# Softmax quotients of the first cross attention: from VectorE's reciprocal to logarithm and exponential on ScalarE and a product on GpSimd

**Profiler page.** One profiled execution on the slowest core, in us unless ns is written; L12 is line 12 of the kernel. 1 busy time (PEld: TensorE's weight loads), 2 busy tenths in 40 slices (PEclk: granted clock), 3 DMA queues, 4 the chain that ended last, 5 costly groups with the idle time before them and its releaser, 6 DMA issues. The chain is left out here.

```text
span 1489.1 us, 31607 instructions
## 1 busy us (share of the span) xinstructions
PE 1129.3 (76%) x12236; PEld 830.5 (56%) x12236; DVE 767.6 (52%) x2116; ACT 513.8 (35%) x1005; POOL 612.5 (41%) x793
## 2 busy tenths in 40 slices
PE   8998578878757369999893469999999995316740
PEld 3454455666546235566552458888888894214530
DVE  1444667898868842222225664455544553571214
ACT  1221545556322024444441222345544443003410
POOL 0000345565633235555552152435544522035864
PEclk7999798999965579999997685899988897656875
DMA  9000120010001001111113210010011101001234
GB/s 390 2 1 1 48 72 23 23 44 2 2 8 43 7 18 38 39 38 40 35 37 102 99 60 2 2 37 22 18 37 37 37 17 30 0 1 32 41 34 120
DMA packets 42352, 60.92 MB, mean 41 GB/s; under 512 B 5329, under 2 KB 34516, under 8 KB 40800
## 3 DMA queue, kind: packets, MB, share of 16 engines
q1 hardware_dynamic: 31968, 45.78, 9.0%
q0 software_dynamic: 10240, 13.12, 4.3%
HBM read 44.21 MB, written 15.20 MB: 40 GB/s over the span
## 5 line engine op out<-in xcount | busy, mean ns | idle before, releaser
L950 DVE TENSOR_REDUCE x_peak<-ps 128x4 f32<-128x308 f32 x256 | 113.1, 474 | 144.5 <-PE ps L866 141.6
L865 PE MATMUL ps<-x_kB,x_qT 32*128 32x256 f32 x512 | 157.7, 476 | 6.8 <-POOL x_kB L1119 3.7
L149 POOL TENSOR_SCALAR veps<-mv 128x4 f32<-128x4 f32 x64 | 14.7, 229 | 312.9 <-DVE mv L144 312.8
L695 POOL TENSOR_TENSOR x_d<-x_r,x_m 128x648 f32<-128x648 f32 x64 | 105.5, 1650 | 86.9 <-DVE x_m L558 85.8
L884 PE MATMUL ps<-x_qT,x_kB 32*128 32x128 f32 (+1 forms) x1280 | 139.5, 334 | 1.5 <-ACT x_mT L1087 1.2
L1582 POOL DMA_INDIRECT moe_y<-tile_y,rt_dst x72 | 73.0, 1014 | 97.2 <-DVE tile_y L1564 96.9
L884 PEld LDWEIGHTS ps<-x_qT,x_kB 32*128 32x128 f32 (+1 forms) x1280 | 110.7, 203 | 2.4 <-issue 1.4
L1557 DVE TENSOR_TENSOR tile_h<-tile_g,ps 128x512 f32<-128x512 f32 x72 | 49.5, 687 | 115.0 <-PE ps L1501 115.0
L1059 ACT ACTIVATE x_pT<-ps 128x512 f32<-128x512 f32 x128 | 76.5, 597 | 89.9 <-PE ps L887 86.8
L866 PEld LDWEIGHTS ps<-x_kB,x_qT 32*128 32x128 f32 x512 | 104.3, 216 | 3.1
L309 DVE TENSOR_TENSOR ret_aT<-ps,decay_T 128x512 f32<-128x512 f32 x64 | 44.2, 691 | 92.0 <-PE ps L246 91.7
(11 more groups left out here) (352 smaller groups left out, 2834.7 us busy)
## 6 DMA issues: line engine op xcount, KB each, us to landing
x_ctx<-ctx_win SPq DMA_DIRECT2D x8, 768.0 KB, 4.3
x_ctx<-ctx_rep SPq DMA_DIRECT2D x8, 720.0 KB, 5.2
moe_y<-moe_y SPq DMA_DIRECT2D x16, 256.0 KB, 3.2
expert_w<-w_T SPq DMA_DIRECT2D x3, 1024.0 KB, 7.1
x_T_sb<-x_T SPq DMA_DIRECT2D x2, 1024.0 KB, 7.9
x_tok_sb<-x_tok SPq DMA_DIRECT2D x1, 2048.0 KB, 14.3
expert_w<-gate_T SPq DMA_DIRECT2D x1, 2048.0 KB, 19.5
expert_w<-up_T SPq DMA_DIRECT2D x1, 2048.0 KB, 23.6
```

What stands on the lines that cost most here:

```text
L695: e.tensor_tensor(c_d[:, u % 2, :, :, 0:WIN], windows(u), c_m[:, u % 2, :].unsqueeze(1).unsqueeze(3).broadcast_to([P, 3, 8, WIN]), ALU.sub ...
L865: e.matmul(to[:, :, 0:64].rearrange("p j (t k) -> p j t k", t=2), q_g, first, start=True, stop=True)
L950: e.tensor_reduce(a_peak[:, b % 2, g, 4 * att:4 * att + 4], ps[:, QUERY_BANKS[u % 3], 0:4 * SK].rearrange("p (j k) -> p j k", j=4), AX.X, ...
```

**Timings so far.**

| | us |
|---|---|
| median of 3 runs | 1480.76 (1474.94 to 1489.95) |
| profiled execution | 1491.13, span 1489.1 |
| busy in the span: PE, PEld | 1129.3, 830.5 |
| busy in the span: DVE, ACT, POOL | 767.6, 513.8, 612.5 |
| DMA | 60.92 MB, mean 41 GB/s |

**Reference program.**

```python
q = decoder_output @ wq_w + wq_b          # k, v: from encoder_output
score = einsum('bhqd,bhkd->bhqk', q, k) / sqrt(KEY_SIZE)
score = score * mask
score = where(score == 0, -1e9, score)
alignment = softmax(score, axis=-1)       # the sums and quotients of this line
context = einsum('bhqk,bhkd->bhqd', alignment, v)
heads = context.reshape(b, -1, H * KEY_SIZE) @ wo_w + wo_b
x = layernorm(x + heads)
```

**Patch.** Where before each pair of batches had a reciprocal and a product on DVE, ACT now copies contexts and sums from bank 6 to SBUF per pair. Once per group ACT takes the logarithm of the sums and the exponential of its negative, POOL multiplies, and ACT adds the bias, over 512 columns. The output projection and its follow-up (`add_up`, `norm_shift`) move from the third to the fourth batch of the next group, `normalized` from the fourth batch to the first of the group after, and the loop has one more step. The stage of the memory layer takes over this stage's semaphores and counts on from where they stood; its instructions stay the same.

```diff
         def jobs7(b):
             G, i = divmod(b, GB)
-            jobs = ((("q", G + 1), ("k", G + 1)), (("V0", G + 1), ("V1", G + 1)), (("out", G - 1), ("V2", G + 1)),
-                    (("renew", G - 2), None))[i]
+            jobs = ((("q", G + 1), ("k", G + 1)), (("V0", G + 1), ("V1", G + 1)), (("V2", G + 1), None),
+                    (("out", G - 1), ("renew", G - 2)))[i]
...
 # x0_vector
-            def inverse_sums(m):
-                e.wait_ge(X.val_full, 2 * m + 2)
-                e.reciprocal(c_over[:, :, :], pair_of_sums(m)[:, :, 1, :]).then_inc(X.raw, 1)
-
-            def contexts(m):
...
-                e.tensor_tensor(c_raw[:, m % 2, :, :], pair_of_sums(m)[:, :, 0, :], c_over[:, :, :],
-                                ALU.mult).then_inc(X.val_free, 1)
...
-                if i == 2 and 0 <= G - 1 < NG:
+                if i == 3 and 0 <= G - 1 < NG:
                     add_up(G - 1)
...
 # x0_scalar
+            def sums_in(m):
+                G, half = divmod(m, 2)
+                e.wait_ge(X.val_full, 2 * m + 2)
+                if G >= 2:
+                    e.wait_ge(X.raw, G - 1)
+                e.copy(c_sums[:, G % 2, :, 2 * half:2 * half + 2, :],
+                       ps[:, 6, :].rearrange("p (b t q) -> p t b q", b=2, t=2)).then_inc(X.val_free, 1)
+
+            def inverse_sums(G):
+                e.wait_ge(X.val_free, 2 * G + 2)
+                if G:
+                    e.wait_ge(X.raw, G)
+                e.activation(c_over[:, :], c_sums[:, G % 2, 1, :, :].rearrange("p b q -> p (b q)"),
+                             ACT.Ln).then_inc(X.over, 1)
+                e.wait_ge(X.over, 2 * G + 1)
+                e.activation(c_over[:, :], c_over[:, :], ACT.Exp, scale=-1.0).then_inc(X.over, 1)
+
+            def contexts(G):
+                e.wait_ge(X.raw, G + 1)
...
+                e.activation(c_cT[:, G % 2, :], c_raw[:, G % 2, :], ACT.Identity,
+                             bias=col("xv_b")).then_inc(X.cT, 1)
...
                 if b % 2 == 1 and 0 <= b // 2 - 1 < NB // 2:
-                    contexts(b // 2 - 1)
+                    sums_in(b // 2 - 1)
+                if i == 1 and 0 <= G - 1 < NG:
+                    inverse_sums(G - 1)
+                if i == 2 and 0 <= G - 1 < NG:
+                    contexts(G - 1)
                 if first:
                     job7(*first)
                 if b < NB:
                     exponentials(2 * b)
-                if i == 3 and 0 <= G - 1 < NG:
-                    normalized(G - 1)
+                if i == 0 and 0 <= G - 2 < NG:
+                    normalized(G - 2)
                 if second:
                     job7(*second)
...
 # x0_gpsimd
+            def quotients(G):
+                e.wait_ge(X.over, 2 * G + 2)
+                if G >= 2:
+                    e.wait_ge(X.cT, G - 1)
+                e.tensor_tensor(c_raw[:, G % 2, :], c_sums[:, G % 2, 0, :, :].rearrange("p b q -> p (b q)"),
+                                c_over[:, :], ALU.mult).then_inc(X.raw, 1)
...
                 if b < NB:
                     shifted(2 * b)
-                if i == 2 and 0 <= G - 1 < NG:
+                if i == 1 and 0 <= G - 1 < NG:
+                    quotients(G - 1)
+                if i == 3 and 0 <= G - 1 < NG:
                     norm_shift(G - 1)
```

More of the change, by code:

```diff
@@ L402, in build @@
         a_scope.close()
-        X = signals("x0", "full7 free7 scored sc_free negated peak soft turned exped val_full val_free raw cT biased "
+        X = signals("x0", "full7 free7 scored sc_free negated peak soft turned exped val_full val_free over raw cT biased "
                     "init zeroed shift")
@@ L421, in build @@
         c_pT = sb("x0_pT", [P, 2, 4, 3, S], scope=x0_scope)
-        c_over = sb("x0_over", [P, 2, S], scope=x0_scope)
-        c_raw = sb("x0_raw", [P, 2, 2, S], scope=x0_scope)
+        c_sums = sb("x0_sums", [P, 2, 2, GB, S], scope=x0_scope)
+        c_over = sb("x0_over", [P, GN], scope=x0_scope)
+        c_raw = sb("x0_raw", [P, 2, GN], scope=x0_scope)
         c_cT = sb("x0_cT", [P, 2, GN], scope=x0_scope)
@@ L431, in build @@
         NU = 2 * NB
-        X_LAST = NB + 7
+        X_LAST = NB + 8
         def jobs7(b):
             G, i = divmod(b, GB)
-            jobs = ((("q", G + 1), ("k", G + 1)), (("V0", G + 1), ("V1", G + 1)), (("out", G - 1), ("V2", G + 1)),
-                    (("renew", G - 2), None))[i]
+            jobs = ((("q", G + 1), ("k", G + 1)), (("V0", G + 1), ("V1", G + 1)), (("V2", G + 1), None),
+                    (("out", G - 1), ("renew", G - 2)))[i]
             made = ("q", "k", "V0", "V1", "V2")
@@ L446, in build @@
                     USE7[job_] = len(USE7)
+        X_END = (len(USE7), len(USE7), *[NU] * 7, NB, NB // 2, 2 * NG, NG, NG, NG, 2, 2, 2 * NG)
         def x0_tensor(e):
@@ L463, in job7 @@
                 elif what == "out":
-                    e.wait_ge(X.cT, 2 * G + 2)
+                    e.wait_ge(X.cT, G + 1)
                     for i in range(GB):
@@ L559, in lowest @@
                                 ALU.min).then_inc(X.peak, 1)
-            def pair_of_sums(m):
-                return ps[:, 6, :].rearrange("p (b t q) -> p b t q", b=2, t=2)
-            def inverse_sums(m):
-                e.wait_ge(X.val_full, 2 * m + 2)
-                e.reciprocal(c_over[:, :, :], pair_of_sums(m)[:, :, 1, :]).then_inc(X.raw, 1)
-            def contexts(m):
-                e.wait_ge(X.raw, m + 1)
-                if m >= 2:
-                    e.wait_ge(X.cT, m - 1)
-                e.tensor_tensor(c_raw[:, m % 2, :, :], pair_of_sums(m)[:, :, 0, :], c_over[:, :, :],
-                                ALU.mult).then_inc(X.val_free, 1)
             def add_up(G):
@@ L587, in x0_vector @@
                 G, i = divmod(b, GB)
-                m = b // 2 - 1
-                paired = b % 2 == 1 and 0 <= m < NB // 2
                 if b == GB:
@@ L595, in x0_vector @@
                     lowest(2 * b - 1)
-                if paired:
-                    inverse_sums(m)
                 if b < NB:
                     negative(2 * b)
-                if paired:
-                    contexts(m)
                 if b < NB:
@@ L647, in exponentials @@
                              ps[:, 4:6, 0:3 * S], ACT.Exp, scale=-NEG).then_inc(X.exped, 1)
-            def contexts(m):
-                G = m // 2
-                e.wait_ge(X.val_free, m + 1)
+            def sums_in(m):
[15 more added lines that the diff above has]
+                e.wait_ge(X.raw, G + 1)
                 if G >= 2:
                     e.wait_ge(X.full7, USE7["out", G - 2] + 1)
-                q0 = 2 * S * (m % 2)
-                e.activation(c_cT[:, G % 2, q0:q0 + 2 * S], c_raw[:, m % 2, :, :].rearrange("p b q -> p (b q)"),
-                             ACT.Identity, bias=col("xv_b")).then_inc(X.cT, 1)
+                e.activation(c_cT[:, G % 2, :], c_raw[:, G % 2, :], ACT.Identity,
+                             bias=col("xv_b")).then_inc(X.cT, 1)
             def normalized(G):
@@ L1632, in moe_left @@
             e.wait_ge(xT_free, RENEWED["fin"] + NG)
-        Y = signals("mem", "chain act mask wc_full wc v_full v s_full s out added")
+        Y, YB = second_life("mem", "chain act mask wc_full wc v_full v s_full s out added", X, X_END)
         y_scope = ExitStack()
@@ L1651, in memory_tensor @@
             e.matmul(ps[:, 7, 0:P], W("w_write"), W("w_read"), start=True, stop=True).then_inc(Y.wc_full, 1)
-            e.wait_ge(Y.wc, 1)
+            e.wait_ge(Y.wc, YB.wc + 1)
             e.wait_ge(setup, EDGE)
@@ L1657, in memory_tensor @@
                     if G >= 2:
-                        e.wait_ge(Y.v, G - 1)
+                        e.wait_ge(Y.v, YB.v + G - 1)
                     for i in range(GB):
@@ L1663, in memory_tensor @@
                     if G >= 2:
-                        e.wait_ge(Y.s, G - 1)
+                        e.wait_ge(Y.s, YB.s + G - 1)
                     for i in range(GB):
@@ L1672, in memory_tensor @@
                     s = g % 2
-                    e.wait_ge(Y.s, g + 1)
-                    e.wait_ge(Y.v, g + 1)
+                    e.wait_ge(Y.s, YB.s + g + 1)
+                    e.wait_ge(Y.v, YB.v + g + 1)
                     if g >= 2:
-                        e.wait_ge(Y.added, g - 1)
+                        e.wait_ge(Y.added, YB.added + g - 1)
                     for i in range(GB):
@@ L1689, in memory_scalar @@
             e.activation(m_sm[:, 4:5], col("log_alpha"), ACT.Exp).then_inc(Y.act, 1)
-            e.wait_ge(Y.chain, 2)
+            e.wait_ge(Y.chain, YB.chain + 2)
             e.activation(m_sm[:, 3:4], m_sm[:, 2:3], ACT.Ln).then_inc(Y.act, 1)
-            e.wait_ge(Y.act, 3)
+            e.wait_ge(Y.act, YB.act + 3)
             e.activation(mT0[:, :], diffs, ACT.Exp, scale=m_sm[:, 3:4]).then_inc(Y.act, 1)
@@ L1695, in memory_scalar @@
                 s = G % 2
-                e.wait_ge(Y.v_full, G + 1)
```

(21 more changed lines are left out.)

**Effect.** Run time went up by 2.6%.

The changed kernel takes 1522.35 us (median of 4 runs, 1513.59 to 1523.31) where the kernel before takes 1477.85; the ratio is 1.0265, with a 95% interval of 1.0211 to 1.0319. It is slower by 2.1 to 3.2%; the ratio makes that about 39 us, the two medians differ by 44.5.

A forecast was written before the change was run, and what follows sets the result against it. No engine was taken as full in the first cross attention; the order of work ties them. Net 2.8 us slower in each of six full groups, 17 us, plus about 4 at the end: 21 us, so 1500 us, range 1478 to 1518.

The forecast's parts named there:

- relief of VectorE: First cross attention: dropping reciprocal and product frees VectorE about 4.3 us per group; two batches' round stays about 6 us regardless.
- 5.5 us are added to ScalarE: Second batch's inverse and normalization moved ahead of key copies: about 5.5 us more on ScalarE, some 4 reaching TensorE.
- the other two batches of a group give back 1.2 us: Group's other two batches: only about 1.2 us back, as the round from score product to next scores takes about 6 us.
- 4 us on the stage's end: End of the first cross attention: about 4 us slower, as nothing there hides loads, logarithm and exponential.
- The strongest way to the other side: ScalarE's slack swallows loads, VectorE's relief counts nearly whole: some 3 us saved per group, about 1460 us; over 1% faster 0.13.

**Why the prediction was right in direction and too small.**

The main cause: in the new order ScalarE does two things between a group's key projection and its V0 copy that it did not do there before, the normalization of an earlier group (1.64 us) and the inverse, logarithm and exponential with two table loads (3.8 us). TensorE needs ScalarE's copies out of the shared bank before it can go on, so each of them stops it, and through TensorE the scores, VectorE and GpSimd. Either one is enough to keep much of the loss. With the inverse left out the kernel took 1508 us, with the normalization moved behind this stretch 1517, with both 1479, level with the 1482 of the kernel before, where the changed kernel takes 1522.

Most of it lies in two of the four steps that TensorE's program has per group (one per batch): from the scores of the first step to those of the third. That stretch took 13.3 us before and 18.0 in the changed kernel, 17.3 with the inverse left out, 17.3 with the normalization moved and 13.2 with both (means of four groups). So each hold alone costs 4 us there, and both together 4.7.

Leaving the inverse out frees GpSimd as well, which in the changed kernel waits 5.33 us for it and has its next shift behind that. How much of the inverse's hold goes over ScalarE's V0 copy and how much over GpSimd was not separated; with the normalization moved TensorE waited 1.86 us for the copy and then 1.04 us for GpSimd.

Point by point:

- The forecast was 1500 us, slower, with a range of 1478 to 1518. Measured were 1522, the right side and 4 us above the range: 21 us of loss were forecast and about 40 measured.
- The prediction held that relief of VectorE is worth little where another engine's round sets the pace. That was right. VectorE's idle time ahead of the score product went from 34.1 to 87.3 us in the stage. The relief is not nothing, though: in the kernel with the inverse left out and the normalization moved the stage ran 8.2 us shorter than before up to its last sums, 2.9 us of it in one step that the profiled kernel before ran at half clock. This gain is what pays for the longer end of the stage there.
- It held that 5.5 us are added to ScalarE in the first two batches of a group, and that some 4 of them reach TensorE. Measured were 4.7: a little short. What the step had wrong was its picture, in which the two pieces add. In one group of the trace the first V projection, V0, waits behind the normalization for 2.35 us where it waited 1.06 before; TensorE then ran at a granted clock of 0.50 for 6 us, so that V0, scores and sums took about as long as the inverse takes on ScalarE. Take one away and the other becomes the wait.
- It held that the other two batches of a group give back 1.2 us. This step failed. They gave back 0.9 us in one step of TensorE's program and lost 1.0 in the next (7.3 us before, 8.3 after, means of four groups), since the add and the norm shift, moved to the fourth batch, now delay the shift right ahead of the q projection: in the same group TensorE waited 2.52 us for it where it waited 1.24, and q then ran at half clock (1.91 us instead of 1.02). A gain in six groups was counted that did not come.
- It put 4 us on the stage's end. This term was mis-sized. The part behind the last sums grew by 9.3 us. About 4 are the inverse, as forecast: with the inverse left out this part took 16.0 us instead of 19.9. The other 5.2 are the turn and copy of the eighth group, which the one step more in the loop brought in and which the prediction did not see in the diff.
- Up to the last sums the stage grew by 27.8 us and behind them by 9.3, 37 in all, in place of 17 and 4.
- The strongest way to the other side, ScalarE's slack taking up the loads and VectorE's relief counting nearly whole, did not come. In the kernel without the logarithm's table loads 16 us came back for 20.5 us of loads.
- The old reciprocal in the new order took 1519 us. So the new place of the work, not the new operations, is already enough for the loss; there it goes in part another way, as the last step of a group took 10.2 to 10.4 us instead of 7.7 to 9.2. The new order came together with the longer chain of the new inverse, and a kernel with the new inverse in the old order was not tried.

The Trainium skill, "ScalarE: Activation LUTs", section "Table sets: the hidden batching unit", lists a set that holds both exp and ln, with which a logarithm followed by an exponential would need no switch between them. In the changed kernel's trace it did not come so: each logarithm had a load ahead of it and each exponential behind it another, 8 and 8. The same page of the Trainium skill, section "What ACT_TABLE_LOAD costs", gives 1283 ns for a load, which the rows show to the digit, and a drain of about 1380 ns with it, which they do not: the copy ahead ended at 325.76, the load began at 325.77 and took 1.28 us, and the logarithm began at 327.06.

With TensorE kept busy by filler matmuls in two of its waits the changed kernel took 1523 us, no less than without: V0 ran at the full clock, and TensorE waited 1.87 us for the V0 copy instead, behind which the half clock came back. How much of the loss the normalization would make with the clock held at full, in a kernel without the inverse, was not tried; that the half clock turns its 1.64 us into 4 us is argued from the timeline.

**What to carry to other kernels.**

An engine that is busy for half of a stage (ScalarE here for 157 of 289 us) can still be the one that others wait for in a short stretch; look at what its copies set free, and put nothing new ahead of them. When two pieces of work hold the same engine in the same stretch, taking away one shows little and taking away both shows all, so a cause is tested with the pair. When a loop is made one step longer, list what the extra step makes run.

**What the runs showed of the hardware.**

TensorE's clock fell to half behind some waits and not behind others of the same length. In the kernel with the inverse left out and the normalization moved a wait of 2.45 us ahead of the first transposes of a group was followed once by transposes of 0.88 us and in the next group by 1.54 us, and then the q projection also slowed:

```profile
301.62 0.88 PE L496 MATMUL ps<-mats_sb,x_d 128*128 128x128 f32 x6 [2.45 <-POOL x_d L697]
...
328.46 1.54 PE L496 MATMUL ps<-mats_sb,x_d 128*128 128x128 f32 x6 [2.45 <-POOL x_d L697]
```

VectorE and GpSimd slowed each other, and the one that started later paid. VectorE's step from x_t to x_r took 0.79 us when GpSimd's shift began 0.16 us behind it, and that shift then took 1.77 us; with VectorE idle the same shift took 1.29 us. Started 0.22 us behind GpSimd's add of the output bias, VectorE's step took 1.71 us (timeline of the kernel after):

```profile
319.41 0.79 DVE L555 SCALAR_TENSOR_TENSOR x_r<-x_t 128x616 f32<-128x616 f32 x1
319.57 1.77 POOL L699 TENSOR_TENSOR x_d<-x_r,x_m 128x648 f32<-128x648 f32 x1 [3.86 <-DVE x_m L562]
...
321.31 1.26 POOL L728 TENSOR_TENSOR x_tok_sb<-x_tok_sb,rows_sb 128x512 f32<-128x512 f32 x1
...
321.53 1.71 DVE L555 SCALAR_TENSOR_TENSOR x_r<-x_t 128x616 f32<-128x616 f32 x1
...
440.54 1.29 POOL L699 TENSOR_TENSOR x_d<-x_r,x_m 128x648 f32<-128x648 f32 x1
```
